# Two of three layer norms take their statistics from accumulator outputs: row sums from VectorE's residual, squares about the mean on ScalarE

**Trace summary.** One profiled execution on the slowest core, in us unless ns is written; L12 is line 12 of the kernel. 1 busy time (PEld: TensorE's weight loads), 2 busy tenths in 40 slices (PEclk: granted clock), 3 DMA queues, 4 the chain that ended last, 5 costly groups with the idle time before them and its releaser, 6 DMA issues. The chain is left out here.

```text
span 4726.0 us, 37812 instructions
## 1 busy us (share of the span) xinstructions
PE 4038.2 (85%) x9232; PEld 1711.5 (36%) x9232; DVE 4309.0 (91%) x3568; ACT 2849.1 (60%) x5589; POOL 3535.3 (75%) x3290
## 2 busy tenths in 40 slices
PE   3778897988979798897988979898997989979777
PEld 1233343434334343343434334343343434334332
DVE  3499999999999999999999999999999999999995
ACT  1466666666666656666666666666666566666652
POOL 2477868778786877868778786877868777786784
PEclk8889998999989999998999989899998989999899
DMA  2303012120211213012130211212012120211200
GB/s 58 116 21 105 23 38 94 38 102 28 71 62 39 96 34 105 23 38 94 38 105 25 74 59 41 94 36 103 23 38 94 42 102 27 94 38 38 79 18 14
DMA packets 126156, 279.95 MB, mean 59 GB/s; under 512 B 23392, under 2 KB 23392, under 8 KB 125936
## 3 DMA queue, kind: packets, MB, share of 16 engines
q1 hardware_dynamic: 125936, 277.54, 17.3%
HBM read 242.85 MB, written 34.64 MB: 59 GB/s over the span
## 5 line engine op out<-in xcount | busy, mean ns | idle before, releaser
L507 POOL TENSOR_TENSOR bx<-u,b_all 128x1024 f32<-128x1024 f32 x1024 | 2409.6, 2356 | 801.4 <-DVE hs L1090 774.7
L1090 DVE TENSOR_TENSOR_SCAN hs<-hs,bx 128x1024 f32<-128x1024 f32 x1024 | 2342.8, 2288 | 143.6 <-ACT hs L635 82.7
L809 PE MATMUL ys<-prod,ident 128*128 128x512 f32 x4096 | 1967.3, 621 | 286.3 <-DVE prod L1067 233.6
L635 ACT ACTIVATE hs<-dt,neg_a 128x512 f32<-128x512 f32 x2048 | 1331.7, 682 | 33.1
L809 PEld LDWEIGHTS ys<-prod,ident 128*128 128x128 f32 x4096 | 778.3, 196 | 1359.9 <-issue 911.0
L1067 DVE TENSOR_TENSOR prod<-hs,c_all 128x1024 f32<-128x1024 f32 x1024 | 1244.7, 1216 | 22.4 <-issue 7.3
L631 ACT ACTIVATE states<-hs 128x2 f32<-128x2 f32 x1022 | 173.7, 170 | 1157.0 <-DVE prod L1067 1152.9
L773 PE MATMUL xb<-xnT,w_in 128*128 128x512 f32 x1024 | 464.7, 597 | 3.9 <-ACT zs L703 2.1
L773 PE MATMUL pre_bank<-xnT,w_in 128*128 128x512 f32 x1024 | 464.5, 596 | 2.9 <-ACT zs L703 2.9
L773 PE MATMUL post_bank<-w_out,zs 128*128 128x512 f32 x1024 | 460.1, 592 | 3.9 <-DVE zs L1050 1.6
L773 PE MATMUL pre_bank<-ffn_wT,pre_qT 128*128 128x512 f32 x512 | 313.9, 769 | 143.2 <-ACT xnT L682 141.5
(11 more groups left out here) (120 smaller groups left out, 3603.5 us busy)
## 6 DMA issues: line engine op xcount, KB each, us to landing
w_in<-in_L_attn_W_in SPq DMA_DIRECT2D x256, 256.0 KB, 2.6
b_all<-params_d SPq DMA_DIRECT2D x128, 512.0 KB, 7.2
c_all<-params_d SPq DMA_DIRECT2D x128, 512.0 KB, 7.1
pre_x<-in_L_attn_x SPq DMA_DIRECT2D x64, 256.0 KB, 2.8
skip_d<-pre_l SPq DMA_DIRECT2D x64, 256.0 KB, 2.0
post_x<-skip_d SPq DMA_DIRECT2D x64, 256.0 KB, 2.7
out_dram<-post_x SPq DMA_DIRECT2D x64, 256.0 KB, 2.0
dt_raw<-params_d SPq DMA_DIRECT2D x16, 256.0 KB, 3.4
```

The lines of the kernel that those rows point to most:

```text
L507: pool.tensor_tensor(bx[:, (m + 1) % 2, :, :], u[:, k % 2, :].rearrange("p (o t) -> p o t", o=1).to_broadcast((P, 2, BT)), b_all[:, 2 * q: ...
L635: act.activation(hs[:, n % RING, h, :], dt[:, k % 2, :], ACT.Exp, scale=neg_a[:, k, 2 * q + h:2 * q + h + 1]).then_inc(decay_ready, 1)
L809: ins = pe.matmul(ys[:, :], ident[:, :], prod[:, pair % PRODS, h, :], start=i + h == 0, stop=i + h == PAIRS)
L1090: dve.tensor_tensor_scan(hs[:, m % RING, :, :].rearrange("p h t -> p (h t)"), hs[:, m % RING, :, :].rearrange("p h t -> p (h t)"), bx[:, m ...
```

**Starting point.**

- time, median of 3 runs: 4723.4 us (4720.85 to 4727.31)
- the profiled execution: its time, its span: 4727.91 us, 4726.0 us
- PE busy: 4038.2 us (85%)
- DVE busy: 4309.0 us (91%)
- ACT busy: 2849.1 us (60%)
- POOL busy: 3535.3 us (75%)
- granted TensorE clock, mean: 0.938

**Computes.**

```python
def _layernorm(x, axis=-1, eps=1e-05):
    m = jnp.mean(x, axis=axis, keepdims=True)
    v = jnp.var(x, axis=axis, keepdims=True)
    return (x - m) / jnp.sqrt(v + eps)

x = x + 0.5 * ffn(_layernorm(x))      # ffn: rows rounded in blocks of 32 to an FP6 grid, times weight.T, plus bias
x = x + mamba(_layernorm(x))          # mamba: RMS norm, W_in, causal convolution of 4 taps, SiLU, scan, W_out
x = x + 0.5 * ffn(_layernorm(x))

# inside mamba, 1024 inner channels with 16 states each:
dt = softplus(dt_raw * w_dt + b_dt)
A_bar = exp(dt[..., None] * A)
Bx = dt[..., None] * Bp[:, :, None, :] * xc[..., None]
h = a * h + bx                        # one step of the scan over 2048 times
y = sum(h * c[:, None, :], axis=-1)
y = (y + xc * D_param) * silu(z)
return y @ W_out + residual
```

**Modification.** The first norm stays as it is. For the second (`mid`) and the third (`post`):

- the residual on VectorE also gives the sum of its row as an accumulator output (`accum_out`); for `post` a `tensor_tensor` becomes a `scalar_tensor_tensor` with a factor of 1.0;
- `bn_stats` and `bn_aggr` on VectorE are gone;
- GpSimd makes minus the mean from the sum, right behind the residual (for `mid` this instruction stood among the later ones before; for `post` it is new);
- ScalarE gets one instruction for each tile, Square of x minus the mean with an accumulator output, one slot behind the residual for `mid`, two for `post`; its 128x512 output goes to a buffer that is written again later;
- GpSimd's inverse roots wait for that instruction and take its sum, divided by 512 in their scale; for `post` they stand two slots later than before (10 in place of 8).

```diff
--- before.py
+++ after.py
@@ -42,8 +42,8 @@
 
 
 AHEAD = -15
-X_LOAD, X_STATS, X_RSTD, X_QUANT, X_TRANS, X_EVAC, X_FFN, X_RES, X_RSTD2, X_NORM2, X_STORE, X_TRANS2, X_EVAC2 = (
-    AHEAD + i for i in (0, 2, 3, 4, 8, 9, 10, 13, 14, 15, 16, 16, 17))
+X_LOAD, X_STATS, X_RSTD, X_QUANT, X_TRANS, X_EVAC, X_FFN, X_RES, X_SQUARE, X_RSTD2, X_NORM2, X_STORE, X_TRANS2, X_EVAC2 = (
+    AHEAD + i for i in (0, 2, 3, 4, 8, 9, 10, 13, 14, 14, 15, 16, 16, 17))
 PRE_STEP = 7
 
 
@@ -56,8 +56,8 @@
 PARAM_SLOT, DT_SLOT = 56, 59
 
 
-Y_LOAD, Y_OUT, Y_RES, Y_RSTD, Y_QUANT, Y_TRANS, Y_EVAC, Y_FFN, Y_LAST, Y_STORE = (
-    5, 3, 7, 8, 12, 16, 17, 17, 19, 20)
+Y_LOAD, Y_OUT, Y_RES, Y_SQUARE, Y_RSTD, Y_QUANT, Y_TRANS, Y_EVAC, Y_FFN, Y_LAST, Y_STORE = (
+    5, 3, 7, 9, 10, 12, 16, 17, 17, 19, 20)
 POST_STEP = 8
 OUT_PARTS = 2
 DT_ADD_SLOT, U_SLOT = 61, 62
@@ -67,15 +67,16 @@
 
 STATS, MOMENTS, ABSMAX, RSCALE = range(1, 5)
 PRE_DVE = RSCALE
-RESIDUAL2, STATS2, MOMENTS2 = range(1, 4)
-MID_DVE = MOMENTS2
-POST_DVE = 1 + RSCALE
+MID_DVE = RESIDUAL2 = 1
+POST_RESIDUAL, POST_ABSMAX, POST_RSCALE = range(1, 4)
+POST_DVE = POST_RSCALE
 
 VAR_EPS, RSTD, SHIFTED, BIASED, SCALE, ROUNDED, DEQUANT = range(1, 8)
 FFN_POOL = DEQUANT
-VAR_EPS2, RSTD2, VAR_RMS, RSTD_RMS, MINUS_MEAN, SHIFT, SHIFT_RMS, GAIN = range(1, 9)
+MINUS_MEAN, VAR_EPS2, RSTD2, VAR_RMS, RSTD_RMS, SHIFT, SHIFT_RMS, GAIN = range(1, 9)
 MID_POOL = GAIN
-NORMED2, RMSED = 1, 2
+SQUARED2, NORMED2, RMSED = 1, 2, 3
+MID_ACT = RMSED
 CONV_STEPS = 3
 SP_STEPS = 4
 
@@ -95,15 +96,24 @@
 class Ffn:
 
 
-    def __init__(self, sb, sem, name, own_q):
+    def __init__(self, sb, sem, name, own_q, two_pass):
         f32 = mybir.dt.float32
         self.x = [sb(f"{name}_x{i}", [P, DM], f32) for i in range(2)]
         self.l = sb(f"{name}_l", [P, DM], f32)
         self.q = sb(f"{name}_q", [P, DM], f32) if own_q else self.l
         self.q8 = sb(f"{name}_q8", [P, DM], mybir.dt.float8e4)
         self.qT = sb(f"{name}_qT", [P, KM, P], f32)
-        self.stats = sb(f"{name}_stats", [P, 6], f32)
-        self.mv = sb(f"{name}_mv", [P, 2], f32)
+        if two_pass:
+            self.total = sb(f"{name}_total", [P, 1], f32)
+            self.mean, self.mean_sign = sb(f"{name}_minus_mean", [P, 1], f32)[:, :], 1.0
+            self.var, self.var_scale = sb(f"{name}_squares", [P, 1], f32)[:, :], 1.0 / DM
+            self.mean_made = sem(f"{name}_mean_made")
+            self.squared = sem(f"{name}_squared")
+        else:
+            self.stats = sb(f"{name}_stats", [P, 6], f32)
+            self.mv = sb(f"{name}_mv", [P, 2], f32)
+            self.mean, self.mean_sign = self.mv[:, 0:1], -1.0
+            self.var, self.var_scale = self.mv[:, 1:2], 1.0
         self.ve = sb(f"{name}_ve", [P, 1], f32)
         self.rstd = sb(f"{name}_rstd", [P, 1], f32)
         self.shift = sb(f"{name}_shift", [P, 1], f32)
...
@@ -420,18 +430,17 @@
             pool.tensor_scalar(half_bias[:, :], half_bias[:, :], 0.5, None, ALU.mult).then_inc(pool_consts, 1)
             pool.wait_ge(pool_consts, 4)
 
-            def inverse_root(f, steps, t, first, scale, eps, out, moments):
-
-                wait(pool, f.dve, moments)
+            def inverse_root(f, steps, t, first, scale, eps, out):
+
                 wait(pool, f.pool, t * steps + first - 1)
-                pool.tensor_scalar(f.ve[:, :], f.mv[:, 1:2], scale, eps, ALU.mult, ALU.add).then_inc(f.pool, 1)
+                pool.tensor_scalar(f.ve[:, :], f.var, scale, eps, ALU.mult, ALU.add).then_inc(f.pool, 1)
                 pool.wait_ge(f.pool, t * steps + first)
                 pool.tensor_tensor(out[:, :], f.ve[:, :], minus_half[:, :], ALU.pow).then_inc(f.pool, 1)
 
             def shift(f, t):
 
                 wait(pool, f.pool, t * FFN_POOL + RSTD)
-                pool.tensor_scalar(f.shift[:, :], f.mv[:, 0:1], f.rstd[:, 0:1], -1.0, ALU.mult, ALU.mult)\
+                pool.tensor_scalar(f.shift[:, :], f.mean, f.rstd[:, 0:1], f.mean_sign, ALU.mult, ALU.mult)\
                     .then_inc(f.pool, 1)
 
             def block_scale(f, absmax):
...
@@ -523,16 +533,21 @@
                     t = nb * TILES + j
                     wait(pool, pre.trans, t)
                     round_and_dequantise(pre, t, t * PRE_DVE + RSCALE)
+                j = tile_starting(m, X_RES, PRE_STEP)
+                if j is not None:
+                    t = nb * TILES + j
+                    pool.wait_ge(mid.dve, t * MID_DVE + RESIDUAL2)
+                    pool.tensor_scalar(mid.minus_mean[:, :], mid.total[:, :], -1.0 / DM, None, ALU.mult)\
+                        .then_inc(mid.pool, 1)
                 j = tile_starting(m, X_RSTD2, PRE_STEP)
                 if j is not None:
                     t = nb * TILES + j
-                    moments = t * MID_DVE + MOMENTS2
-                    inverse_root(mid, MID_POOL, t, VAR_EPS2, 1.0, LN_EPS, mid.rstd, moments)
-
-                    inverse_root(mid, MID_POOL, t, VAR_RMS, 1.0 + RMS_EPS, RMS_EPS * LN_EPS, mid.rrms, moments)
                     base = t * MID_POOL
-                    pool.tensor_scalar(mid.minus_mean[:, :], mid.mv[:, 0:1], -1.0, None, ALU.mult).then_inc(mid.pool, 1)
-                    pool.wait_ge(mid.pool, base + MINUS_MEAN)
+                    pool.wait_ge(mid.act, t * MID_ACT + SQUARED2)
+                    inverse_root(mid, MID_POOL, t, VAR_EPS2, 1.0 / DM, LN_EPS, mid.rstd)
+
+                    inverse_root(mid, MID_POOL, t, VAR_RMS, (1.0 + RMS_EPS) / DM, RMS_EPS * LN_EPS, mid.rrms)
+                    pool.wait_ge(mid.pool, base + RSTD_RMS)
                     pool.tensor_tensor(mid.shift[:, :], mid.minus_mean[:, :], mid.rstd[:, :], ALU.mult)\
                         .then_inc(mid.pool, 1)
                     pool.tensor_tensor(mid.shift_rms[:, :], mid.minus_mean[:, :], mid.rrms[:, :], ALU.mult)\
@@ -540,19 +555,27 @@
                     pool.tensor_scalar(mid.gain[:, :], mid.rstd[:, :], 1.0, None, ALU.add).then_inc(mid.pool, 1)
 
             def post_part(pb, m):
+                j = tile_starting(m, Y_RES, POST_STEP)
+                if j is not None:
+                    t = pb * TILES + j
+                    pool.wait_ge(post.dve, t * POST_DVE + POST_RESIDUAL)
+                    wait(pool, post.squared, t)
+                    wait(pool, post.pool, (t - 1) * FFN_POOL + SHIFTED)
+                    pool.tensor_scalar(post.mean, post.total[:, :], -1.0 / DM, None, ALU.mult).then_inc(post.mean_made, 1)
                 j = tile_starting(m, Y_RSTD, POST_STEP)
                 if j is not None:
                     t = pb * TILES + j
-                    inverse_root(post, FFN_POOL, t, VAR_EPS, 1.0, LN_EPS, post.rstd, t * POST_DVE + 1 + MOMENTS)
+                    pool.wait_ge(post.squared, t + 1)
+                    inverse_root(post, FFN_POOL, t, VAR_EPS, post.var_scale, LN_EPS, post.rstd)
                     shift(post, t)
                 j = tile_starting(m, Y_QUANT + 1, POST_STEP)
                 if j is not None:
                     add_bias(post, pb * TILES + j, post.x[j % 2])
-                    block_scale(post, (pb * TILES + j) * POST_DVE + 1 + ABSMAX)
+                    block_scale(post, (pb * TILES + j) * POST_DVE + POST_ABSMAX)
                 j = tile_starting(m, Y_QUANT + 3, POST_STEP)
                 if j is not None:
                     t = pb * TILES + j
-                    round_and_dequantise(post, t, t * POST_DVE + 1 + RSCALE)
+                    round_and_dequantise(post, t, t * POST_DVE + POST_RSCALE)
 
             def slot(b, par, m, scan, pre_on, ahead_on, post_on):
                 if scan and m < SLOTS - 1 or pre_on and m == SLOTS - 1:
@@ -662,6 +685,14 @@
                     wait(act, params_stored, nb * 16)
                     wait(act, first_b_stored, nb * 16)
                     evacuate(pre, nb * TILES + j)
+                j = tile_starting(m, X_SQUARE, PRE_STEP)
+                if j is not None:
+                    t = nb * TILES + j
+                    act.wait_ge(mid.pool, t * MID_POOL + MINUS_MEAN)
+                    wait(act, trans2, t)
+                    wait(act, conv_dve, nb * CH * CONV_STEPS)
+                    act.activation(mid.xn[:, :], mid.x[:, :], ACT.Square, bias=mid.minus_mean[:, :],
+                                   accum_out=mid.var).then_inc(mid.act, 1)
                 j = tile_starting(m, X_NORM2, PRE_STEP)
                 if j is not None:
                     t = nb * TILES + j
@@ -670,8 +701,6 @@
                     wait(act, pre.pool, (t + (j < TILES - 1)) * FFN_POOL + ROUNDED)
                     act.activation(pre.l[:, :], mid.x[:, :], ACT.Identity, scale=mid.gain[:, :],
                                    bias=mid.shift[:, :]).then_inc(mid.act, 1)
-                    wait(act, trans2, t)
-                    wait(act, conv_dve, nb * CH * CONV_STEPS)
                     act.activation(mid.xn[:, :], mid.x[:, :], ACT.Identity, scale=mid.rrms[:, :],
```

(62 more changed lines are left out.)

**After the run.** Run time went up by 2.0%.

The kernel got slower: 4815.16 us (median; 4811.85 to 4824.09) against 4722.12 us of before on the same chip, a ratio of 1.0197 with a 95% interval of 1.0181 to 1.0213. The profiled execution took 4824.09 us, its span is 4821.7 us.

What follows compares the result with a forecast made beforehand. VectorE was taken to set the pace where the second and third norms run, with GpSimd close behind, and TensorE at the input projection. The sum was 4723 - 60 + 12 = 4675 us, range 4635 to 4712 us.

Steps and rivals of the forecast that it cites:

- The saving on VectorE: Statistics of the second and third norms leave VectorE: 111 us gone, 13 to 23 us back for reads, about 93 net.
- How much of it reaches the end: Of VectorE's 93 us, 60% to 70%, about 60 us, shorten the kernel, limited by GpSimd and TensorE's full stretches.
- The chain gets longer by two hops, which the slots between should absorb: Chain of residual, mean, squares, inverse root in the norms: two more hops, absorbed by slots between, no term in the sum.
- the way to the slower side: GpSimd waits in program order for residual and squares, ScalarE delays decays; 1 us per tile, about 4760 us; chance 0.08.
- ScalarE's share: 128 added instructions, some 120 us on ScalarE, delay decays where slots have SiLUs and table loads: 10 to 15 us.

**Why the prediction was wrong.**

Forecast were 4675 us, 48 us faster, with a range of 4635 to 4712 us; measured were 4815.16 us, 93 us slower.

Main cause of the outcome: GpSimd works in program order, and the change makes it wait there for a value of the current tile, ahead of the inputs (`bx`) that VectorE's scan needs next. With both waits taken away and every instruction of the change kept, the kernel took 4705.57 us in place of 4815.16 us. (Scans are numbered 0 to 63 within a block, one for each slot.)

**The saving on VectorE was right in size.** Forecast was 111 us of statistics gone and 13 to 23 us given back for accumulator reads, 93 us net. The reads took 83 and 81 ns, 10.5 us in all, and VectorE's busy time fell by 88.8 us. (That is less than 111 - 10.5 us, as neighbouring instructions overlap in the traces and the sums of groups count this twice.)

**How much of it reaches the end: the first step that failed.** I let 60% to 70% through, as GpSimd at 17.07 of 18 us busy still left room. That was the fullest stretch; the seven stretches of 18 us from 2162 to 2288 us have 12.6 to 17.1 us. What counts is where VectorE already waited for GpSimd: 56.6 of the 59.7 us for which its scan waited for `bx` stand at scans 1, 8 and 15 of the blocks, right behind places where the change saves time. With GpSimd's new waits for the current tile taken away (the norms then use the sums of the tile before), the kernel was 18 us faster than before, 11.6 us of them ahead of the first scan. Of 4.85 us saved in a steady block 3.2 us came back as VectorE's waits for GpSimd, and 0.56 us were left at the end of the block. These 18 us are net of what the squares cost on ScalarE; what the relief is worth without them no run shows.

**"The chain gets longer by two hops, which the slots between should absorb": the step that decided the sign.** The prediction's sum has nothing for it; it cost 110 us. GpSimd's minus-mean stands in the slot of the residual, which VectorE in slot 62 issues only behind the product: GpSimd idles 3.05 us, and the step from scan 0 to scan 1 of each block takes 2.4 us longer. Its inverse roots stand behind ScalarE's squares, which in slot 6 come behind three SiLUs and two table loads: it idles 2.79 us, and the step to scan 8 takes 2.9 us longer. With the wait for the residuals gone alone the time was 4765.65 us, with the wait for the squares gone alone 4781.23 us, with both gone 4705.57 us, of 4815.16 us with both. I had named just this as the way to the slower side, at 1 us for each of 128 tiles, and its price was near: 110 us are 0.86 us for each tile. What made that sum too low, 4760 us, was the gain of 93 us set against it, of which 18 us reached the end, and I gave it a chance of 0.08. I counted the hops' length against the slots between and didn't ask who stands still meanwhile, and what that engine owes the scan next.

**The third norm** by itself costs 7 us (4730.65 us): its blocks are 0.83 us shorter, but behind the last scan, where a wait is hidden by nothing, it takes 16 us more. The prediction left that stretch out. Of the 16 us 13 go with the waits for the residuals (84.6 us fall to 71.6 us): the mean of one tile stands in GpSimd's program ahead of the rounding of the tile before, and waits. **The second norm** by itself costs 66 us (4789.97 us).

**ScalarE's share** was forecast as 10 to 15 us, through decays that come later. The squares added to the kernel before cost 27 us (4750.40 us). The decays do come later at scan 31 of each block (36.6 us of waiting where it was 27.5), but not for SiLUs and table loads: by the trace ScalarE waits there for TensorE, and TensorE's weight loads of the last FFN wait 37 us longer for ScalarE's evacuation. The term was about half of what it should be, and the way was only in part the one forecast.

What stays open: the parts don't add up. The norms alone cost 66 and 7 us of the 93 us, the waits alone give back 50 and 34 us of 110 us. The traces show where most of the latter rest lies (11 us in the step from scan 22, 8 us ahead of the first scan), but no run takes these apart.

**What to carry to other kernels.**

When work moves off the busiest engine, look not at the length of the new chain but at each engine on which a new wait is put: what stands behind that wait in its program, and whether the bottleneck already waits for that engine there. Here the engine that feeds the bottleneck waited for a value of the current tile in the slot in which it arises, and lost 110 us. Two remedies suggest themselves, and no run here tried them: a slot between the value and its use, and the producer ahead of long work such as the SiLUs with their table loads.

Look for the places where the bottleneck already waits for another engine. What is saved right ahead of such a place mostly lengthens that wait: here 3.2 us of 4.85 us in a block.

**What the runs showed of the hardware that was not expected.**

- An accumulator output is cheap on VectorE, 81 to 83 ns for its read, and `scalar_tensor_tensor` with it takes as long (681 ns) as the `tensor_tensor` without it took before (681 ns). In the trace the read starts together with the next instruction (read and scan both at 2481.30 us), so it holds nothing up there. On ScalarE the read takes 186 to 190 ns.
- A Square of 128x512 with a bias from a buffer takes 711 to 714 ns, less than the 799 ns of the Abs with scale and bias by which it was priced; with its read it comes to 0.90 us. No table load was added: 48 of 1283 ns at each of the four places, before and after.
